# Regrouped matmul runs, paired evictions and padded operand rows in an embedding-bag kernel

### What is the reference?

```python
pooled = jax.vmap(lambda w, i: w[i].mean(axis=1), in_axes=(0, 1), out_axes=1)(emb, idx)  # (512, 16, 64)
cat = pooled.reshape(B, -1)
h = jax.nn.relu(cat @ W0 + b0)      # 1024 -> 512
h = jax.nn.relu(h @ W1 + b1)        # 512 -> 256
out = (h @ W2 + b2)[:, 0]           # 256 -> 1
```

### Which lines change?

Four things change together.

1. Order on TensorE: a half's seven pieces of the table are summed in groups of four and three (high and middle of four pieces, count burst, low of four, count burst, high and middle of three, count burst, low of three); before, the groups were two, two, one, two. The first half keeps small groups.
2. Evictions: the two banks of a count step, adjacent in PSUM, are evicted by one instruction; ScalarE takes seven of the nine steps and VectorE two. Before, each bank had its own instruction, and most steps were shared by both engines.
3. Layout: a row of `counts` grows from 86 to 88 words (344 to 352 bytes) and a row of `onehot_h` from 98 to 100 pairs of bf16 (392 to 400 bytes). The operands keep their shapes.
4. ScalarE's and VectorE's order follows: piece 3 is split a half earlier, and the slot sums of gathered rows move ahead of the last bursts.

```diff
+    XP = X + -X % 4
+    HP = CH + -CH % 4
-    ACT_STEPS = (1, 4, 7)
-    DVE_STEPS = STEPS - len(ACT_STEPS)
+    KEEPS = ((0, 2, 3, 4, 5, 6, 8), (1, 7))
...
-        return [g for g in range(NG) if min(2 * max(0, -(-(33 * g - 5) // 50)), NH) == u]
+        return [g for g in range(NG) if min(max(1, -(-(67 * g + 20) // 50)), NH) == u]
...
-        counts = [sb(f"counts{hb}", [P, CH, X], I32) for hb in range(2)]
+        counts = [sb(f"counts{hb}", [P, CH, XP], I32) for hb in range(2)]
-        onehot_h = sb("onehot_h", [P, YP // 2, CH, 2], BF16)
+        onehot_h = sb("onehot_h", [P, YP // 2, HP, 2], BF16)
...
-        ps_count = [[psum(f"ps_count{k}_{g}") for g in range(2)] for k in range(BANKS)]
+        ps_pair = [ctx.enter_context(nc.psum_tensor(f"ps_count{k}", [P, 1024], F32)) for k in range(BANKS)]
+        ps_count = [[pair[:, 512 * g:512 * g + 512] for g in range(2)] for pair in ps_pair]
...
+        def pair_kept(hb, s):
+            n = min(BS, Y - s * BS)
+            return (counts[hb][:, :, 2 * s * BS:2 * (s * BS + n)].rearrange("p h (y g) -> p h y g", g=2),
+                    ps_pair[s % BANKS][:].rearrange("p (g c) -> p g c", g=2)[:, :, 0:n * CH]
+                    .rearrange("p g (y h) -> p h y g", h=CH))
...
@@ VectorE keep @@
-                if s in ACT_STEPS:
+                if s not in KEEPS[1]:
                     return
-                nc.vector.tensor_copy(counts[hb][:, :, 2 * s * BS + 1:2 * (s * BS + n):2],
-                                      count_bank(s)[1][:, 0:n * CH].rearrange("p (y h) -> p h y", h=CH)
-                                      ).then_inc(kept[1], 1)
+                dst, src = pair_kept(hb, s)
+                nc.vector.tensor_copy(dst, src).then_inc(kept[1], 1)
...
@@ ScalarE keep @@
-                for g in range(2 if s in ACT_STEPS else 1):
-                    last = nc.scalar.activation(counts[hb][:, :, 2 * s * BS + g:2 * (s * BS + n) - 1 + g:2],
-                                                count_bank(s)[g][:, 0:n * CH].rearrange("p (y h) -> p h y", h=CH),
-                                                ACT.Copy)
-                last.then_inc(kept[0], 1)
+                if s not in KEEPS[0]:
+                    return
+                dst, src = pair_kept(hb, s)
+                nc.scalar.activation(dst, src, ACT.Copy).then_inc(kept[0], 1)
...
@@ TensorE half @@
-                for k in (0, 1):
-                    sum_hi_mid(k)
-                for k in (0, 1):
-                    sum_lo(k)
-                count_burst(0)
-                for k in (2, 3):
-                    sum_hi_mid(k)
-                count_burst(1)
-                for k in (2, 3):
-                    sum_lo(k)
-                if part is not None:
-                    turn_indices(part)
-                sum_hi_mid(4)
-                count_burst(2)
-                sum_lo(4)
-                for k in (5, 6):
-                    sum_hi_mid(k)
-                for k in (5, 6):
-                    sum_lo(k)
+                if isinstance(t, int) and t == 0 and hb == 0:
...
+                else:
+                    for k in range(4):
+                        sum_hi_mid(k)
+                    count_burst(0)
+                    for k in range(4):
+                        sum_lo(k)
+                    if part is not None:
+                        turn_indices(part)
+                    count_burst(1)
+                    for k in range(4, NP):
+                        sum_hi_mid(k)
+                    count_burst(2)
+                    for k in range(4, NP):
+                        sum_lo(k)
```

### Where does the old version spend its time?

One profiled execution on the slowest core, in us unless ns is written; L12 is line 12 of the kernel. 1 busy time (PEld: TensorE's weight loads), 2 busy tenths in 40 slices (PEclk: granted clock), 3 DMA queues, 4 the chain that ended last, 5 costly groups with the idle time before them and its releaser, 6 DMA issues.

```text
span 540.7 us, 16354 instructions
## 1 busy us (share of the span) xinstructions
PE 519.4 (96%) x6614; PEld 397.0 (73%) x6614; DVE 463.4 (86%) x698; ACT 403.7 (75%) x510; POOL 391.6 (72%) x376
## 2 busy tenths in 40 slices
PE   1689999999999999999999999999999999999998
PEld 0467777777777877777787877877778777877442
DVE  6899899999999899999899999899999889975200
ACT  5897797887778878778778778778778778772012
POOL 6777777777777777777777777777777777777200
DMA  7334424424334334334334244234234234358000
GB/s 215 94 92 129 125 61 127 128 59 126 95 92 129 94 93 125 92 93 127 88 96 125 61 115 135 62 99 145 60 96 145 71 92 130 84 136 179 13 0 0
DMA packets 28458, 54.45 MB, mean 101 GB/s; under 512 B 9603, under 2 KB 10883, under 8 KB 28420
## 3 DMA queue, kind: packets, MB, share of 16 engines
q1 hardware_dynamic: 16900, 42.11, 25.5%
q0 software_dynamic: 11520, 11.82, 11.1%
HBM read 53.90 MB, written 0.00 MB: 100 GB/s over the span
## 4 chain that ended last, share of the span: by engine, by line
PE 79%; DVE 14%; issue 4%; ACT 2%; DMA 1%; SPq 0%; DVEq 0%; ACTq 0%
PE ps_sum L750 42%; PE ps_sum L760 22%; PE ps_count L716 8%; PE ps_count L827 5%; DVE rest L391 3%; DVE onehot_h L403 3%; DVE counts L435 2%; DVE lo L397 2%; DVE onehot_q L403 2%; PE ps_sum L855 1%; DVE bag_rows L477 1%; ACT counts L586 1%; ACT onehot_h L607 1%; DMA idx_y<-in_r_idx 1%; PE ps_count L813 0%
## 5 line engine op out<-in xcount | busy, mean ns | idle before, releaser
L324 POOL DMA_INDIRECT rows<-in_L_rec_emb,idx_rows x360 | 388.0, 1078 | 109.7 <-issue 109.2
L750 PE MATMUL ps_sum<-counts,hi_mid 128*128 128x258 fp8e3 x2254 | 285.4, 281 | 3.6 <-ACT counts L586 2.1
L750 PEld LDWEIGHTS ps_sum<-counts,hi_mid 128*128 128x128 bf16 x2254 | 211.2, 97 | 67.3 <-issue 19.5
L586 ACT ACTIVATE counts<-ps_count 128x490 int32<-128x490 f32 (+1 forms) x276 | 159.1, 710 | 24.5 <-PE ps_count L716 24.3
L760 PE MATMUL ps_sum<-counts,lo 128*64 128x258 fp8e3 x2254 | 150.1, 281 | 0.0
L760 PEld LDWEIGHTS ps_sum<-counts,lo 128*64 128x64 bf16 x2254 | 118.5, 108 | 19.9 <-issue 11.0
L568 ACT ACTIVATE onehot_h<-onehot_h,worth 128x4312 bf16<-128x4312 bf16 x22 | 85.6, 3889 | 40.7 <-DVE onehot_h L403 40.7
L397 DVE TENSOR_TENSOR lo<-rest 128x448 bf16<-128x448 f32 x168 | 99.7, 634 | 2.9
L391 DVE TENSOR_TENSOR rest<-values 128x448 f32<-128x448 f32 x168 | 97.0, 617 | 0.7
L578 ACT ACTIVATE hi_mid<-rest 128x896 bf16<-128x896 bf16 x84 | 83.0, 988 | 17.9 <-DVE rest L391 17.9
L435 DVE CAST counts<-ps_count 128x490 int32<-128x490 f32 x138 | 82.8, 646 | 11.0 <-PE ps_count L716 10.9
(11 more groups left out here) (43 smaller groups left out, 61.5 us busy)
## 6 DMA issues: line engine op xcount, KB each, us to landing
values<-in_L_rec_emb SPq DMA_DIRECT2D x84, 448.0 KB, 3.5
rows<-in_L_rec_emb,idx_rows POOLq DMA_INDIRECT x360
counts<-in_L_rec_W SPq DMA_DIRECT2D x2, 768.0 KB, 9.4
idx_y<-in_r_idx SPq DMA_DIRECT2D x2, 300.0 KB, 5.2
w<-in_L_rec_W SPq DMA_DIRECT2D x1, 512.0 KB
counts<-in_L_rec_W SPq DMA_DIRECT2D x1, 512.0 KB, 12.1
idx_in<-in_r_idx SPq DMA_DIRECT2D x1, 200.0 KB, 3.0
idx_y<-in_r_idx SPq DMA_DIRECT2D x2, 60.0 KB, 2.6
```

Of the source, the lines that this page charges most:

```text
L324: nc.gpsimd.indirect_dma_start(rows[:, g % SLOTS, j, :], None, emb_rows, bass.IndirectOffsetOnAxis(ap=idx_rows[:, t - TG0, n, j:j + 1].bit ...
L586: last = nc.scalar.activation(counts[hb][:, :, 2 * s * BS + g:2 * (s * BS + n) - 1 + g:2], count_bank(s)[g][:, 0:n * CH].rearrange("p (y h ...
L750: nc.tensor.matmul(ps_sum[hb][:, 0:BH], hi_mid[:, k, c, :, :].rearrange("p a d -> p (a d)"), count_bytes[hb][:, k * PC + c, 0:F, :], start ...
```

### What were the times without the change?

| what | value |
|---|---|
| median of 3 runs | 542.47 us (542.33 to 542.82) |
| profiled execution, its own time | 542.54 us |
| its span in the profile | 540.7 us |
| TensorE matmuls busy | 519.4 us, 96% |
| VectorE busy | 463.4 us, 86% |
| ScalarE busy | 403.7 us, 75% |
| GpSimd busy | 391.6 us, 72% (its 360 gathers: 388.0 us, and 109.7 us between them) |
| granted TensorE clock | 1.00 |
| chain that ended last: TensorE, VectorE | 79%, 14% |
| 155.00 to 216.70 us, three halves | TensorE matmuls 61.62 us busy, VectorE 57.56, ScalarE 52.58 |

### What was expected?

TensorE was taken to set the pace at 20.6 us a half; fewer runs drop about 0.5 us in 22 of 23 halves, about 10.7 us, with padding at nothing, giving 532 us, range 528 to 539.

### Did it help?

The kernel needs nearly the same time, 0.47% less.

The changed kernel takes 540.3 us (median of 18 runs, 537.98 to 542.48) against 542.79 us for the kernel before (18 runs, 542.29 to 542.96): a ratio of 0.9953, 95% interval 0.9943 to 0.9964. It is faster, but by 2.5 us where about 10 were forecast, and the time lies above the range. The profiled execution took 539.77 us, its span is 537.9 us. TensorE's matmuls are busy for 508.2 us instead of 519.4, so some 11 us of busy time did go; the span fell by only 2.8 us.

What follows compares the result with a forecast made beforehand.

Steps and rivals of the forecast that it cites:

- Fewer runs save 10.7 us: On TensorE, 2 runs of each kind a half instead of 4 drop about 0.5 us in 22 halves, about 10.7 us.
- The padding saves nothing: Longer count and one-hot rows priced at nothing, since high-and-middle matmuls already started an even 0.12 us apart.
- Nothing else holds TensorE: Paired evictions should lighten the engines that keep up: ScalarE 7 larger evictions a half instead of 12, VectorE 2 instead of 6.
- Gathers that the change leaves alone keep their end: At the kernel's end, GpSimd's gathers stay unchanged, so the last gathered rows are still summed at 508.8 us.
- The room that the forecast saw there: At the end, last first-layer products need the last gathered sum, so only some 11 to 13 us of gain can show.
- A paired eviction might cost twice two single ones: Rival: interleaved bank reads give ScalarE some 16 us of evictions a half, exceeding TensorE's 20 us; about 575 us; slower 0.09.

### Why the forecast had the direction right and the size wrong

The forecast of 532 us was a sum: fewer, longer runs of matmuls save 10.7 us on TensorE; the padding saves nothing; nothing else holds TensorE; and the last gathered rows, summed at 508.8 us, leave room for that much. The kernel took 540.3 us, against 542.79 before.

**The main cause of the small gain is that GpSimd's gathers took over.** The gain of about 10 us on TensorE's runs is real, but the rows of the tables that are not summed densely now come too late, twice: the last first-layer products wait for the last gathered sum (ready at 515.65 us instead of 508.8), and the sums of earlier slots, which the change moved ahead of evictions, hold VectorE, which then evicts late and stops TensorE. With 18 of 20 rows gathered the changed kernel took 531.88 us, 8.4 us less, while the kernel before with the same cut took 542.22, 0.1% less. In the changed kernel with this cut the last products followed TensorE's other work without a wait.

Point by point:

- *Fewer runs save 10.7 us.* The mechanism was right and the size near. With 18 of 20 rows gathered and sums that read a single row, the changed kernel's span is 527.5 us; that of the kernel before with 18 rows gathered is 540.3, which makes 12.8 us. The padding alone took the span from 540.7 to 538.1 us, so some 10.2 us belong to the new order (a subtraction, not a run). An undisturbed half went from 20.61 to 20.46 us by the padding and to 20.03 with the rest, 0.43 us where 0.5 was forecast, or 9.5 us in 22 halves (0.5 us would be 11 us there, not 10.7). That the whole came still closer is luck: halves 2 and 4 to 6, which held TensorE before, took 2.3 us less beyond that, and the first half, forecast to stay, grew by 1.4 us.
- *The padding saves nothing.* Wrong. Alone it took the kernel from 542.70 to 540.04 us. The forecast read starts of matmuls rounded to 0.01 us, 0.12 us apart, and the effect is about 1.2 ns a high-and-middle matmul (118.6 to 117.5 ns), some ten times finer than that reading. That is 0.12 of the 0.15 us that an undisturbed half gained; the rest came from shorter count steps. The Trainium skill, page "SBUF — State Buffer", section "Specifications (TRN2)", says that SBUF has 16-byte lines and that an access which crosses to a new line pays. The direction agrees, with 1.2 ns here, but the mechanism is not shown: the low matmuls read the same rows and stayed at 1.77 us for 28, and a pass over the 344 bytes of a row touches 22 such lines, whether it begins on a line or 8 bytes into one.
- *Nothing else holds TensorE.* Wrong, and this step cost most. The forecast followed the evictions and passed over the moved sums of gathered rows. TensorE lost 7.7 us in halves 5, 6, 9, 13, 17 and 21 (dense sums ending at 493.95 us, and at 486.25 without late rows and long sums), of which the kernel before lost 1.1 us too, in halves 5 and 6. Two things work together here: sums of 2.4 us in odd halves, where VectorE splits four pieces, and rows that had not landed (VectorE waited 0.70 us for them in half 17 and 3.22 in half 21). They do not split cleanly: shorter gathers alone brought the end of the dense sums to 488.75 us, sums of a single row alone to 488.86 (in a run whose gathers began 1.8 us earlier), so either gives back about 5 us. No run put the sums back behind the evictions.
- *Gathers that the change leaves alone keep their end.* Wrong. The 360 gathers took 393.2 us instead of 388.0, and the first began at 9.21 us instead of 7.40. The late start is taken as scatter (7.27 to 8.31 us in the other traces here); the slowing came in both of the changed kernel's traces with all rows (391.9 us with short sums). Of the 6.9 us by which the last sum came later, 1.8 are the start and about 5.2 the slowing. The late sum cost 2.7 us at the tail: with 7.7 us on TensorE, 527.5 + 7.7 + 2.7 is the span of the changed kernel's profiled run, 537.9 us. The room that the forecast saw there, 11 to 13 us, was also too wide by its own readings: the last first-layer products began at 519.24 us and the sum was ready at 508.8, which leaves 10.4 us, less than the saving that it forecast. The chain of the kernel before has them so:

```profile
519.24 10.50 PE ps_count L827 x24
```

- *A paired eviction might cost twice two single ones.* It costs 1006 ns on ScalarE against 2 x 710. (Twice two single ones would be 7 x 2.84 = 19.9 us of ScalarE's evictions a half, not the 16 that the forecast had for this case.) With sums of a single row halves 5 to 17 had no waits, so pairing did not hold TensorE there; pairing alone left the time where it was (ratio 0.9999).

How VectorE slows a gather is seen on the timeline of the changed kernel, VectorE and GpSimd together:

```profile
210.91 3.29 DVE L414 TENSOR_TENSOR onehot_q<-number,index_q 128x1536 bf16<-128x1536 bf16 x4
...
212.12 1.30 POOL L335 DMA_INDIRECT rows<-in_L_rec_emb,idx_rows  x1 [0.30 <-issue]
213.73 1.30 POOL L335 DMA_INDIRECT rows<-in_L_rec_emb,idx_rows  x1 [0.30 <-issue]
215.33 0.94 POOL L335 DMA_INDIRECT rows<-in_L_rec_emb,idx_rows  x1 [0.30 <-issue]
215.36 0.49 DVE L457 SCALAR_TENSOR_TENSOR dense_sum<-ps_sum,part_sum 64x258 f32<-64x258 f32 x1 [1.16 <-ACT part_sum L615]
215.88 2.41 DVE L486 TENSOR_REDUCE bag_rows<-rows 128x64 f32<-128x1280 f32 x1
216.58 0.94 POOL L335 DMA_INDIRECT rows<-in_L_rec_emb,idx_rows  x1 [0.30 <-issue]
```

A gather that begins under the one-hot comparison takes 1.30 us here; under a reduction or the sum out of PSUM it takes 0.94. Over the whole trace (the first four gathers left out), those with no tensor-tensor operation in their first 0.4 us take about 0.945 us on average in both kernels; the others take 1.129 us before (246 of them) and 1.149 us after (248). So not more gathers were met, but each was held longer. Not every tensor-tensor operation holds a gather: those that in their first 0.4 us meet only the one that makes the low part (`lo<-rest`) take 0.947 us before (63 of them) and 0.944 after (69). Those that meet a one-hot comparison or `rest<-values` take 1.193 us before (182) and 1.231 after (177).

The Trainium skill, "GPSIMD Engine Reference", section "1. Specifications", says that GpSimd shares its SBUF interfaces with VectorE and contends with VectorE instructions that have two SBUF inputs. The trace agrees in part: only operations with two tensors from SBUF lengthen a gather (0.94 to 1.30 us), but `lo<-rest`, which reads two as well, does not. Why the new order holds each a little longer stays open. Pairing alone gave 390.4 us, about half of the rise; and the kernel before with 18 rows gathered, in the old order, also has 1.219 us under the comparisons and `rest<-values` (170 gathers), so a shift in when the gathers meet these operations may be enough.

### What carries over to other kernels?

An engine that runs from start to end beside the critical one is the next limit: before pricing a gain, set its last piece against the new end, and let it move too; with another order on VectorE the gathers took 393.2 us instead of 388.0. Work that waits for another engine's data does not belong ahead of an eviction that the critical engine needs: the changed kernel's half 21 took 23.59 us instead of 20.03. With a tenth of the gathers out of the way, in both kernels, this change was worth 1.9% instead of 0.5%. An effect of 1% in the time from one matmul to the next does not show in starts rounded to 10 ns: take it over long runs and many of them.

### What did the runs show of the hardware?

TensorE's clock can fall in a wait for the last gathered sum. In the changed kernel with sums of a single row and all gathers, TensorE was busy for 0.87 us in the 3 us before 511, and the granted clock then fell (stretch, length, busy, count, granted clock, DMA share, GB/s):

```profile
508.00:511.00 3.00, 0.87 (x5) 1.00 0.11 22
511.00:514.00 3.00, 2.80 (x4) 0.59 0.03 5
514.00:517.00 3.00, 3.00 (x7) 0.84 0.00 0
517.00:520.00 3.00, 3.00 (x8) 1.00 0.00 0
```

A part of the time at 1.2 GHz instead of 2.4 made the last 24 first-layer matmuls take 12.23 us instead of 10.50. In the profiled run of the change a wait of 2.17 us was followed by a full clock (10.54 us for the same matmuls). The changed kernel's 18 runs have mean clocks of 0.994 to 1.0 and spread over 4.5 us, those of the kernel before over 0.7 us. Five of the 18 are at 1.0, with a median of 538.93 us, and 13 below it, with 540.47; so some 1.5 us of the median go with the clock, and the sum 527.5 + 7.7 + 2.7 above, from a run at 1.0, does not hold them. The wait at the tail fits that, as seven of the changed kernel's eight runs with 18 rows gathered, where it is gone, are at 1.0. It was not tried by itself, and it is not the only way: with the pairing alone four of ten runs are at 0.997 (median 543.30 us, the others 542.29), though its profiled run has no wait at the tail.
